# An attention and feed-forward block on eight cores: single-chunk feed-forward tail, other banks, packed weight pieces, and a new order on every engine

**Trace summary.** The page is one execution under the profiler, slowest core; times in us unless marked ns, Lnnn a source line. Parts: engine busy times, 40 slices in busy tenths (PEclk is TensorE's granted clock), DMA queues, the critical chain, the costliest instruction groups (busy, mean ns, idle before and its releaser), DMA issues.

```text
span 53.2 us, 1267 instructions; the slowest of 8 cores (51.8 to 53.2 us)
## 1 busy us (share of the span) xinstructions
PE 47.3 (89%) x414; PEld 41.1 (77%) x414; DVE 35.7 (67%) x159; ACT 34.9 (66%) x118; POOL 29.4 (55%) x45
## 2 busy tenths in 40 slices
PE   0999996999669999999999999999999999999800
PEld 0999995877358766897988987888778799999600
DVE  0063468793958769959997799984699704885540
ACT  4502329546999999999999989997910964017000
POOL 4925331900679997999994979359540704004210
PEclk9999999999999999999999999999999999999999
DMA  0495799994100000000000000000000000000101
GB/s 0 117 190 121 191 340 324 313 298 158 72 3 0 0 18 0 6 0 0 0 0 0 12 0 0 0 0 0 0 0 0 0 12 0 0 0 0 49 0 49
DMA packets 1573, 3.02 MB, mean 57 GB/s; under 512 B 160, under 2 KB 1056, under 8 KB 1568
## 3 DMA queue, kind: packets, MB, share of 16 engines
q1 hardware_dynamic: 1568, 2.96, 19.3%
HBM read 2.83 MB, written 0.13 MB: 56 GB/s over the span
## 4 chain that ended last, share of the span: by engine, by line
PE 66%; DMA 18%; SPq 3%; POOL 2%; ACT 2%; DVE 1%; issue 1%; DVEq 0%
DMA w_sb<-w_qkv 18%; PE bank L837 13%; PE bank L822 12%; PE bank L806 9%; PE bank L858 8%; PE bank L888 4%; PE bank L894 4%; PE bank L903 3%; PE bank L871 3%; SPq L246 2%; PE bank L776 2%; POOL w_lo L277 2%; ACT w_hi L358 2%; PE bank L778 2%; PE bank L777 2%; PE bank L786 1%
## 5 line engine op out<-in xcount | busy, mean ns | idle before, releaser
L292 POOL TENSOR_TENSOR probs<-probs,inv_total 128x512 f32<-128x512 f32 (+1 forms) x15 | 13.5, 913 | 3.3 <-DVE inv_total L540 3.2
L386 ACT ACTIVATE probs<-probs,neg_max 128x256 f32<-128x256 f32 (+1 forms) x32 | 14.4, 460 | 0.0
L533 DVE CUSTOM_DVE_ANT_0 probs<-bank,mask 128x256 f32<-128x256 f32 (+1 forms) x32 | 9.7, 351 | 0.9 <-PE bank L806 0.8
L822 PE MATMUL bank<-ident,probs 128*128 128x128 f32 x48 | 7.6, 280 | 0.0
L837 PE MATMUL bank<-probsT,v_sb 128*64 128x128 f32 x96 | 7.3, 282 | 0.1
L398 ACT COPY probsT<-bank 128x256 f32<-128x256 f32 x18 | 5.7, 384 | 2.6 <-PE bank L822 2.6
L909 PE MATMUL bank<-ident 128*128 128x128 f32 x24 | 5.3, 406 | 1.4 <-POOL ident L260 1.4
L277 POOL TENSOR_TENSOR w_lo<-w_sb,w_hi 128x128 fp32r<-128x128 f32 (+2 forms) x4 | 2.9, 732 | 6.6 <-ACT w_hi L358 6.6
L386 ACT ACTIVATION_READ_ACCUMULATOR probs<-probs,neg_max 128x1 f32 x32 | 6.5, 202 | 0.0
L837 PEld LDWEIGHTS bank<-probsT,v_sb 128*64 128x64 f32 x96 | 5.2, 136 | 1.5 <-issue 0.9
L358 ACT ACTIVATE w_hi<-w_sb 128x128 fp32r<-128x128 f32 (+2 forms) x8 | 2.9, 412 | 5.1 <-DMA w_sb<-w_qkv 5.1
(11 more groups left out here) (103 smaller groups left out, 100.2 us busy)
## 6 DMA issues: line engine op xcount, KB each, us to landing
w_sb<-w_qkv SPq DMA_DIRECT2D x1, 768.0 KB, 9.8
wo_sb<-w_out SPq DMA_DIRECT2D x1, 512.0 KB, 10.6
wf_sb<-w_ffn SPq DMA_DIRECT2D x1, 512.0 KB, 11.4
w_sb<-w_qkv SPq DMA_DIRECT2D x2, 192.0 KB, 4.1
w_sb<-w_qkv SPq DMA_DIRECT2D x1, 384.0 KB, 5.8
x_sb<-x SPq DMA_DIRECT2D x1, 128.0 KB, 2.2
out<-y SPq DMA_DIRECT2D x2, 64.0 KB, 1.6
col_sb<-columns SPq DMA_DIRECT2D x1, 71.0 KB, 10.9
```

The source lines that it names most:

```text
L292: nc.gpsimd.tensor_tensor(p_, p_, inv_total[:, s].unsqueeze(2).to_broadcast([P, 2, keys(s)]), ALU.mult).then_inc(probs_ready, 1)
L386: nc.scalar.activation(p_, p_, ACT.Exp, bias=neg_max[:, s, h:h + 1], scale=-1.0, accum_out=total[:, s, h:h + 1]).then_inc(exp_done, 1)
L533: nc.vector.tensor_tensor_reduce(out=probs[:, s, h, 0:k], in0=ps_score[s][h], in1=mask[:, 2 * P - k:], scale=1.0, scalar=MASKED, op0=ALU.a ...
L822: last = nc.tensor.transpose(ps_T[s][:, o:o + P], probs[:, s, h, kt * P:(kt + 1) * P], ident[:])
```

**Starting point.**

| what | value |
|---|---|
| time, median of 3 runs | 55.1 us (55.03 to 55.41) |
| time of the profiled execution | 55.13 us |
| span of its slowest core | 53.2 us (the cores: 51.8 to 53.2) |
| TensorE matmul busy | 47.3 us, 89% of the span |
| VectorE, ScalarE, GpSimd busy | 35.7, 34.9, 29.4 us |
| chain that ended last | TensorE 66%, the load of w_qkv 18% |

**Computes.**

```python
x = x + attention(layernorm(x), w_qkv, w_out)          # causal, softmax over at most 256 keys

def ffn(x, ln1_g, ln1_b, w1, b1, ln2_g, ln2_b, w2, b2):  # dim 128, hidden 512
    h = layer_norm(x, ln1_g, ln1_b)
    h = einsum('bsd,hd->bsh', h, ternary_quant(w1)) + b1
    h = gelu(h, approximate=False)
    h = layer_norm(h, ln2_g, ln2_b)
    return einsum('bsh,dh->bsd', h, ternary_quant(w2)) + b2

x = x + ffn(layernorm(x), ...)
```

**Modification.** The feed-forward tail is issued in single chunks: `w2_sums` in four parts, `gram` and `down` of the first tile mixed with `up` of the second, and the second tile's third and fourth `up` chunks share one PSUM bank. The sums of w2 move from bank 7 to bank 6, so the first `down`, which writes bank 6, waits until they are read. The variance of the second layer norm takes one VectorE instruction fewer, by a row of -1 beside the row of +1 in gT. w_qkv lies in memory piece by piece instead of row by row. The matmuls that keep TensorE busy at the start are split 6, 2, 4 instead of 6, 4, 2. The lists of all four compute engines are in another order throughout.

```diff
-        ps_up = [..., [bank[n][:, P:2 * P] for n in (1, 4, 5, 3)]]
+        ps_up = [..., [bank[n][:, a * P:(a + 1) * P] for n, a in ((1, 1), (4, 1), (5, 1), (5, 2))]]
-        ps_w2 = bank[7][:, 2 * P:]
+        ps_w2 = bank[6][:, 2 * P:]
-        WARM = (6, 4, 2)
+        WARM = (6, 2, 4)
@@ SyncE: w_qkv
-                sp.dma_start(w_sb[:, a:z], w_qkv[:, a:z]).then_inc(w_loaded[n], 16)
+                piece = w_qkv[a * P * 3 * PD:z * P * 3 * PD].rearrange("(p r) -> p r", p=P)
+                sp.dma_start(w_sb[:, a:z].rearrange("p n c d -> p (n c d)"), piece).then_inc(w_loaded[n], 16)
@@ GpSimd
-            nc.gpsimd.memset(gT[:], 1.0).then_inc(zeroed, 1)
+            nc.gpsimd.memset(gT[:, :, :, P:P + 1], 1.0)
+            nc.gpsimd.memset(gT[:, :, :, P + 1:], -1.0).then_inc(zeroed, 1)
...
             normalise(2)
+            normalise(3)
+            normalise(4)
             join_qk(4)
-            normalise(3)
             join_qk(5)
+            normalise(5)
             join_qk(6)
+            normalise(6)
             join_qk(7)
-            normalise(4)
-            normalise(5)
-            normalise(6)
@@ ScalarE: gelu, and the head of its list
-                    act.wait_ge(up_made, HC if f == 0 else HC + c + 1)
+                    act.wait_ge(up_made, HC if f == 0 else HC + (c + 1 if c < 2 else HC))
...
-            qk_high(0)
+            w_high(0, 0)
+            w_high(0, 1)
+            w_high(1, 0)
+            w_high(1, 1)
             w_high(2, 0)
             w_high(2, 1)
+            qk_high(0)
             qk_high(1)
             v_high(0)
             qk_high(2)
             w_high(3, 0)
             w_high(3, 1)
-            qk_high(3)
             exponential(0, 0)
             exponential(0, 1)
+            qk_high(3)
             exponential(1, 0)
             exponential(1, 1)
+            qk_high(4)
             v_high(1)
+            v_copy(0)
+            exponential(2, 0)
             weight_sum(0)
-            v_copy(0)
+            exponential(2, 1)
+            qk_high(5)
+            exponential(3, 0)
             probsT_copy(0)
-            qk_high(4)
             probsT_copy(1)
-            qk_high(5)
...
@@ VectorE: ln3, and the head of its list
-                nc.vector.tensor_scalar(sum_sq[:, f:f + 1], sums, sums, -LN_EPS * HID * HID, ALU.mult, ALU.add)
-                nc.vector.tensor_tensor_reduce(out=diagonal[:, f], in0=ps_gram[f][:, 0:P], in1=ident[:], scale=1.0,
-                                               scalar=0.0, op0=ALU.mult, op1=ALU.add,
-                                               accum_out=sq_sum[:, f:f + 1]).then_inc(sq_ready, 1)
+                nc.vector.tensor_scalar(sum_sq[:, f:f + 1], ps_gram[f][:, P:P + 1], ps_gram[f][:, P + 1:P + 2],
+                                        LN_EPS * HID * HID, ALU.mult, ALU.add).then_inc(sq_ready, 1)
                 dve.wait_ge(sq_ready, f + 1)
-                nc.vector.scalar_tensor_tensor(out=var3[:, f:f + 1], in0=sq_sum[:, f:f + 1], scalar=float(HID),
-                                               in1=sum_sq[:, f:f + 1], op0=ALU.mult,
-                                               op1=ALU.subtract).then_inc(var3_ready, 1)
+                nc.vector.tensor_tensor_reduce(out=diagonal[:, f], in0=ps_gram[f][:, 0:P], in1=ident[:], scale=float(HID),
+                                               scalar=sum_sq[:, f:f + 1], op0=ALU.mult, op1=ALU.add,
+                                               accum_out=var3[:, f:f + 1]).then_inc(var3_ready, 1)
...
+            xT_high(0)
+            q_low(0)
+            xT_high(1)
+            xT_low(0)
+            xT_low(1)
+            q_low(1)
+            q_low(2)
             qk_low(0)
-            q_low(2)
-            dve.wait_ge(consts, 2)
             qk_low(1)
-            mask_and_max(0)
             v_low(0)
             qk_low(2)
+            mask_and_max(0)
             q_low(3)
             mask_and_max(1)
...
@@ TensorE: w2_sums, down, and both ends of its list
-            def w2_sums():
+            def w2_sums(n, half):
...
-                pe.wait_ge(h0_ready, 1)
-                for n in range(2):
-                    for c in range(HC):
+                pe.wait_ge(probsT_ready, key_tiles(STEPS - 1))
+                for c in range(half * HC // 2, (half + 1) * HC // 2):
...
-                if f == 1:
+                if f == 0:
+                    pe.wait_ge(rows_ready, 1)
+                else:
                     pe.wait_ge(x_bias_ready, 1)
...
             project_first_qk()
             project_qk(1)
+            project_qk(2)
             scores(0)
-            project_qk(2)
             project_qk(3)
+            project_v(0)
             scores(1)
-            project_v(0)
             project_v(1)
             project_qk(4)
             scores(2)
...
-            w2_sums()
-            gram(0, (0, 1, 2))
+            w2_sums(0, 0)
+            w2_sums(0, 1)
+            w2_sums(1, 0)
+            w2_sums(1, 1)
+            gram(0, (0,))
+            gram(0, (1,))
+            transpose_h(1)
+            gram(0, (2,))
+            down(0, (0,))
+            down(0, (1,))
+            down(0, (2,))
+            up(1, (0,))
+            up(1, (1,))
+            up(1, (2,))
+            up(1, (3,))
             gram(0, (3,))
-            transpose_h(1)
-            down(0, range(HC))
-            up(1, range(HC))
-            gram(1, range(HC))
-            down(1, range(HC))
+            down(0, (3,))
+            gram(1, (0,))
...
+            gram(1, (3,))
+            down(1, (0,))
...
+            down(1, (3,))
```

More of the change, by code:

```diff
@@ L24 @@
 CORES = 8
+W_PIECES = ((0, 1), (1, 2), (2, 4), (4, 8))
 LN_EPS = 1e-5
@@ L33, in build_block @@
     S, E = x.shape
-    _, PAIRS, _, PD = w_qkv.shape
+    PAIRS, PD = w_out.shape[1], w_out.shape[0]
     D = PD // 2
@@ L57, in build_block @@
     out_tiles = out.rearrange("(q p) e -> p q e", p=P)
-    W_PIECES = ((0, 1), (1, 2), (2, 4), (4, 8))
     with ExitStack() as ctx:
@@ L119, in build_block @@
         sum_sq = sb("sum_sq", [P, QT])
-        sq_sum = sb("sq_sum", [P, QT])
         diagonal = sb("diagonal", [P, QT, P])
@@ L155, in build_block @@
         ps_hT = [bank[7][:, P:2 * P], bank[5][:, 0:P]]
-        ps_up = [[bank[2][:, c * P:(c + 1) * P] for c in range(HC)], [bank[n][:, P:2 * P] for n in (1, 4, 5, 3)]]
+        ps_up = [[bank[2][:, c * P:(c + 1) * P] for c in range(HC)],
+                 [bank[n][:, a * P:(a + 1) * P] for n, a in ((1, 1), (4, 1), (5, 1), (5, 2))]]
         ps_gram = [bank[0][:, 0:P + 2], bank[2][:, 0:P + 2]]
@@ L344, in _ @@
             normalise(13)
+            normalise(14)
             ln2_power(0)
-            normalise(14)
             w2_gains()
@@ L406, in gelu @@
                 for c in range(HC):
-                    act.wait_ge(up_made, HC if f == 0 else HC + c + 1)
+                    act.wait_ge(up_made, HC if f == 0 else HC + (c + 1 if c < 2 else HC))
                     nc.scalar.activation(gT[:, f, c, 0:P], ps_up[f][c], ACT.Gelu,
                                          bias=b1[:, c:c + 1]).then_inc(gelu_done, 1)
-            for n in range(2):
-                for c in range(2):
-                    w_high(n, c)
-            qk_high(0)
+            w_high(0, 0)
+            w_high(0, 1)
+            w_high(1, 0)
+            w_high(1, 1)
             w_high(2, 0)
             w_high(2, 1)
+            qk_high(0)
             qk_high(1)
@@ L422, in _ @@
             w_high(3, 1)
-            qk_high(3)
             exponential(0, 0)
             exponential(0, 1)
+            qk_high(3)
             exponential(1, 0)
             exponential(1, 1)
+            qk_high(4)
             v_high(1)
+            v_copy(0)
+            exponential(2, 0)
             weight_sum(0)
-            v_copy(0)
+            exponential(2, 1)
+            qk_high(5)
+            exponential(3, 0)
             probsT_copy(0)
-            qk_high(4)
             probsT_copy(1)
-            qk_high(5)
-            exponential(2, 0)
-            exponential(2, 1)
-            exponential(3, 0)
+            qk_high(6)
             exponential(3, 1)
-            weight_sum(1)
             exponential(4, 0)
             exponential(4, 1)
-            qk_high(6)
             qk_high(7)
             exponential(5, 0)
+            exponential(5, 1)
+            weight_sum(1)
             probsT_copy(2)
             probsT_copy(3)
-            exponential(5, 1)
             exponential(6, 0)
@@ L453, in _ @@
             exponential(8, 0)
-            probsT_copy(5)
             exponential(8, 1)
             exponential(9, 0)
+            probsT_copy(5)
+            probsT_copy(6)
             exponential(9, 1)
             exponential(10, 0)
+            probsT_copy(7)
             exponential(10, 1)
-            probsT_copy(6)
-            probsT_copy(7)
             exponential(11, 0)
@@ L468, in _ @@
             exponential(13, 1)
+            probsT_copy(11)
```

(143 more changed lines are left out.)

**Predicted.** TensorE was taken as the bound from 15.05 us on, a transfer and two casts before it. Tail and packing gains and new waits summed to 55.1 - 0.15 - 0.15 + 0.1 = 54.9 us, range 54.0 to 55.9.

**After the run.** The kernel now needs 2.8% more time.

The changed kernel takes 56.78 us (median of 4 runs) beside 55.12 us before: ratio 1.028, 95% interval 1.019 to 1.038. On another chip, beside two of the experiments, it was 1.035 (1.023 to 1.048). Both intervals lie above 1, so the kernel is slower; the forecast was 54.9 us.

What follows compares the result with a forecast made beforehand.

Steps and rivals of the forecast that it cites:

- score 0 comes about 0.8 us later, mostly hidden by slack before 15.05: Start: third weight piece rounded before pair 0's Q and K delays first scores 0.8 us, mostly hidden before TensorE becomes bound.
- The strongest way to slower: Delayed first scores push masks, exponentials and casts of pairs 3 to 5 late: about 0.3 us waited three times, 56.0 us.
- The tail and the packing: Tail: second tile's grams take 0.90 instead of 1.05 us, giving back 0.15; contiguous w_qkv pieces: another 0.15 in the sum.
- the shorter layer norm saves nothing: End of the tail: shorter layer-norm arithmetic gives no gain, because the last y waits for the last down matmul.

**Why the prediction was wrong.**

The prediction was 54.9 us, a small gain; the measured time is 56.78 us, 1.66 us more than before.

**Where the time went.** The main cause is the new order at the start. ScalarE takes the third weight piece ahead of the first pair's Q and K, and works its list in order, so it waits for a transfer with finished work behind it; VectorE makes the first maxima after V's low part and pair 2's. With these steps put back, and all the rest of the new order and the tail left in, the ratio fell from 1.035 (1.023 to 1.048) to 0.999 (0.994 to 1.004) on one chip. With only ScalarE's step put back, and the steps of VectorE and TensorE that go with it, 1.014 (1.007 to 1.022) was left, and TensorE waited 0.6 us for the first maxima. With the third piece put ahead of the first pair in the kernel before, on ScalarE and VectorE alone, the ratio was 1.031 (1.025 to 1.037). So the two are not a sum of fixed prices; the likeliest reason is that each delays the same chain, from the first casts to the projection of pair 4.

**The step that failed: "score 0 comes about 0.8 us later, mostly hidden by slack before 15.05".** The prediction allowed for the third piece ahead of pair 0 on ScalarE with 0.8 us, and took it as mostly free. Three things were off.

- The slack was read from the core whose last weight piece landed latest, at 12.47 us. There TensorE waited 0.5 us twice ahead of pair 4's projection. On the other cores that piece was in use by 11.0 to 11.6 us, and TensorE waited for K's low part 0.2 us. Core 4 of the kernel before:

```profile
13.97 0.38 PE L776 MATMUL bank<-xT_hi,w_hi 128*128 128x256 f32 x1 [0.18 <-POOL w_lo L277]
```

A slowest core tells of that core's transfers; the slack of a schedule is what the others show too.

- The delay was larger. No working stands behind the 0.8 us; it is about what the two casts of the third piece take, 0.72 us. The wait for that piece to land comes on top. On core 4 ScalarE began pair 0's casts at 7.72 us before; in the changed kernel it waited until 8.52 for the piece and began them at 9.15:

```profile
7.72 0.65 ACT L371 CAST qk_hi<-bank 128x256 fp32r<-128x256 f32 x2 [0.47 <-PE bank L768]
```

```profile
8.52 0.72 ACT L359 ACTIVATE w_hi<-w_sb 128x256 fp32r<-128x256 f32 x2 [1.45 <-DMA w_sb<-w_qkv]
9.15 0.62 ACT L372 CAST qk_hi<-bank 128x256 fp32r<-128x256 f32 x2
```

On TensorE of this core, which kept its clock, pair 2's projection began at 9.49 us before, with the first scores done, and at 10.34 after, with the first scores (0.55 us) still to come: 10.34 + 0.55 - 9.49 = 1.4 us. Core 7, the slowest of the changed kernel, gives 10.90 + 0.55 - 9.71 = 1.7 us. The four cores that kept the clock lose another 0.2 to 0.4 us up to pair 4's projection, which on core 4 begins at 15.05 instead of 13.28. No wait for the first maxima is listed there.

- The wait lowered the clock of TensorE, which the prediction did not have at all. On the four cores that lost it, the stretch from pair 2's to pair 4's projection takes 5.9 us; on three that kept it 4.7 and on one 4.5. So it cost 1.2 to 1.4 us on those cores, and the slowest core makes the time. Changed kernel, first core 7, then core 1:

```profile
10.90 0.39 PE L784 MATMUL bank<-xT_hi,w_hi 128*128 128x256 f32 x1 [2.65 <-DVE qk_lo L523]
...
16.81 0.28 PE L784 MATMUL bank<-xT_hi,w_hi 128*128 128x256 f32 x1
```

```profile
9.96 0.39 PE L784 MATMUL bank<-xT_hi,w_hi 128*128 128x256 f32 x1 [1.33 <-DVE qk_lo L523]
...
14.47 0.27 PE L784 MATMUL bank<-xT_hi,w_hi 128*128 128x256 f32 x1
```

The granted clock of core 7, in stretches of 2 us (busy times of five engines with their instructions, then the clock, the DMA share and GB/s):

```profile
12.00:14.00 2.00, 2.00 (x13) 1.87 (x12) 1.67 (x7) 1.95 (x4) 0.37 (x1) 0.58 0.59 186
14.00:16.00 2.00, 2.00 (x10) 1.11 (x8) 1.46 (x1) 1.17 (x5) 0.91 (x1) 0.57 0.00 0
16.00:18.00 2.00, 2.00 (x17) 1.73 (x17) 1.88 (x7) 1.38 (x5) 0.95 (x1) 1.00 0.00 0
```

TensorE had waited 2.6 us, and from 12.4 to 16 us it ran near the lower of its two levels, 1.2 GHz, though busy all the time. The Trainium skill, "TensorE: Matmul & The Clock Gate", section "What's actually happening", says that the lower clock is the state of rest and that activity releases it; the trace agrees, with 0.57 after the wait and 1.00 from 16 us on.

How much of the 1.66 us the lost clock makes stays open. With the third piece put ahead of the first pair in the kernel before, the six cores that kept the clock ended at 52.3 to 53.0 us and the two that lost it at 54.0 and 54.3, so there it made most of the loss. But with six idle matmuls put into the wait of the changed kernel no core's mean clock fell below 0.99, and the ratio was still 1.027 (1.020 to 1.034); on five cores these matmuls held pair 2 back themselves.

**The strongest way to slower named the wrong place.** It saw masks and casts of pairs 3 to 5 come late, 0.3 us three times. Waits of 0.2 to 0.3 us are there, but later: one near 36 us on every core and one near 33 us on four. The middle of the kernel, from the weight sums to the sums of w2, takes 16.7 to 17.1 us instead of 16.4 to 16.5. But the kernel that keeps them and has only its start put back is as fast as the kernel before within about half a per cent. Over the executions that its ratio compares, half of the cores end by 52.3 us, against 52.2 for the kernel before on that chip, and the slowest at 52.8 on average in both. So the middle is longer, and how much of that reaches the time stays open.

**The tail and the packing: expected 0.15 us each, no gain shown.** With the old order ahead of the tail, and tail, banks, packing and warm-up as changed, the ratio was 0.997 (0.993 to 1.001), which fits no gain as well as the expected 0.3 us (0.995). The grams did shrink from 1.05 to 0.91 us, but the first six `down` parts took some 0.12 us more than at the pace of before; that they wait for the bank that now holds the sums of w2 is the likeliest reason, and was not tried by itself. The packing's 0.15 us had no row behind it; the last piece took 8.2 to 9.8 us to land before and 8.0 to 9.5 after, and the third came no sooner (5.5 to 6.3, then 5.9 to 6.8). With the weights row by row in the changed kernel the ratio was 1.034 (1.029 to 1.038): the loss does not come from the packing. That the shorter layer norm saves nothing was not tried by itself, and the reason given, that the last y waits for the last `down`, does not hold as it stands. It fits the chain of the kernel before, where L903 is `down` and L664 VectorE's next step:

```profile
49.38 0.91 PE bank L903 x8
...
50.38 0.36 DVE centred L664
```

In the changed kernel the chain of every core runs from the last gram through VectorE to the last y. On core 7 VectorE ends the first tile's y at 52.06 and begins the second tile's next step at 52.08; the last `down` ends by the model at 51.96. The two end almost together.

**What to carry to other kernels.**

On an engine that works a fixed list in order, a step that waits for a transfer should not stand ahead of a step whose input will be there first, above all where that step feeds the bound engine and frees its banks. Read the slack of such a place on every core, not on the slowest one, and price a long wait of the matmul engine with the slower matmuls that may follow it. When several lists are reordered together, judge them together: one engine's old list among the others' new ones cost 10.8%.

**What the runs showed of the hardware.**

A lost clock comes late and outlasts its cause. After a wait of 2.6 us that ended at 10.90, the matmuls still ran at full pace until 12.4 us; then 3.6 us of full work ran near the lower level (0.58 and 0.57 in the stretches above), and this cost 1.2 to 1.4 us. Not every core with such a wait lost it: in the changed kernel cores with 1.6, 1.9, 2.0 and 2.6 us did, another with 1.6 did not. With the third piece put ahead of the first pair in the kernel before, a core that had waited 1.3 us lost it, and one that had waited 1.5 us did not.

VectorE and GpSimd held each other up where each takes a low part from two operands in SBUF. Core 4 of the changed kernel, GpSimd first:

```profile
13.07 1.28 POOL L278 TENSOR_TENSOR w_lo<-w_sb,w_hi 128x512 fp32r<-128x512 f32 x1 [1.97 <-ACT w_hi L359]
```

```profile
13.27 1.63 DVE L499 SCALAR_TENSOR_TENSOR w_lo<-w_sb,w_hi 128x512 fp32r<-128x512 f32 x1
```

With the start and the first maxima put back, VectorE came first (core 4 again):

```profile
12.46 0.68 DVE L499 SCALAR_TENSOR_TENSOR w_lo<-w_sb,w_hi 128x512 fp32r<-128x512 f32 x1
...
12.71 1.60 POOL L278 TENSOR_TENSOR w_lo<-w_sb,w_hi 128x512 fp32r<-128x512 f32 x1 [1.72 <-ACT w_hi L359]
```

The same step of VectorE took 0.68 us when it began first and 1.63 when it began second, and GpSimd's 1.28 and 1.60. The Trainium skill, "SBUF — State Buffer", section "Who interferes with whom", says that a VectorE instruction with two SBUF inputs contends with a GpSimd instruction that reads SBUF, and that the order of issue decides which of the two blocks. The trace agrees: each step is longer where it came second. So an order that brings two such steps together also decides which of them pays. On core 4 of the changed kernel VectorE's step ends at 14.90 us and TensorE begins pair 4's projection at 15.05. No run here tells what share of the loss this had.
